# Audio tower kernel: one channel matrix built a step later, and the second half of the position sum moved into the next step

## What was changed

On GpSimd, LC of group k+1 was made in step k, behind QN of group k+1. Now LC of group k is made in step k, still behind QN of group k+1. On PE, `add_products(k, 1)` stood at the end of step k, behind the first convolution half of group k+1; it now stands in step k+1 between the two halves of `up`. On ACT, the first half of the GELU now stands ahead of the copy of psY to YC. No operation is added or removed.

```diff
-            def spread_out(g):
-
-                pool.wait_ge(ls_ready, sum(g >= first for first in LAMBDA[:3]))
-                wait_from_one(pool, yc_done, g - 1)
-                pool.tensor_tensor(LC[:, g % 2], LS[:, GB * DK * g:GB * DK * g + GB * DK].unsqueeze(2).broadcast_to([128, GB * DK, NH]),
-                                   K[:, K_MB:K_MB + NH].unsqueeze(1).broadcast_to([128, GB * DK, NH]), ALU.mult).then_inc(lc_ready, 1)
-
...
-                if k == 0:
-                    spread_out(0)
-                if on(k, 1, NG - 1):
-                    spread_out(k + 1)
+                if on(k, 0, NG):
+                    pool.wait_ge(ls_ready, sum(k >= g for g in LAMBDA[:3]))
+                    wait_from_one(pool, yc_done, k - 1)
+                    pool.tensor_tensor(LC[:, k % 2], LS[:, GB * DK * k:GB * DK * k + GB * DK].unsqueeze(2).broadcast_to([128, GB * DK, NH]),
+                                       K[:, K_MB:K_MB + NH].unsqueeze(1).broadcast_to([128, GB * DK, NH]), ALU.mult).then_inc(lc_ready, 1)
                 if k == 0:
                     pool.wait_ge(v_ready, 5)
                     gs = slice(4, G8)
                     pool.tensor_tensor(VC[:, gs, 3:6], three_shifts(gs), VC[:, gs, 0:3].bitcast(f32), ALU.subtract).then_inc(v_ready, 1)
-                    spread_out(1)
...
+                if on(f, 0, NG):
+                    gelu(f, 0)
                 if on(g, 0, NG):
                     act.wait_ge(sum_done, 2 * g + 2)
                     wait_from_one(act, ht_done, g - 1)
                     act.activation(YC[:, g % 2], psY[:, :, 0:S], ACT.Copy).then_inc(yc_ready, 1)
                 if on(f, 0, NG):
-                    gelu(f, 0)
                     gelu(f, 1)
...
                 if on(f, 0, NG - 1):
                     up(f, 0)
+                if on(g, 0, NG):
+                    add_products(g, 1)
+                if on(f, 0, NG - 1):
                     up(f, 1)
...
                 if on(k + 1, 0, NG):
                     conv(k + 1, 0)
-                if on(k, 0, NG):
-                    add_products(k, 1)
```

## The program it belongs to

```python
h = tok(x, W, b)                              # path signatures of depth 4, 64 x 63 tokens, 128 features
# attention, on the layer norm of h; B=64, T=63, 8 heads, DK=16
q = bn(x @ Wq + bq).reshape(b, H, DK, t)
k = softmax((x @ Wk + bk).reshape(b, DU, DK, t))
v = bn(x @ Wv + bv).reshape(b, DU, DK, t)
lam_c = einsum('bukt,buvt->bkv', k, v)
Yc = einsum('bhkt,bkv->bhvt', q, lam_c)
lam_p = relu(conv3x3(v, Wpos))
Yp = einsum('bhkt,bkvt->bhvt', q, lam_p)
h = h + (Yc + Yp).reshape(b, H * DK, t).transpose(0, 2, 1) @ Wout + bout
# feed forward, on the layer norm of h: 8 experts, the best one for each token, and a shared part
y = sum_e comb[n, e] * (silu(xf @ w1[e].T) * (xf @ w3[e].T)) @ w2[e].T
h = h + y + gelu(xf @ sw1.T) @ sw2.T
```

## Where the time went without the edit

| | before |
|---|---|
| median of 3 runs | 603.23 us |
| profiled execution, own time | 604.21 us |
| its span | 602.4 us |
| mean granted clock of TensorE | 0.985 |
| PE busy | 571.7 us (95%) |
| DVE busy | 453.1 us (75%) |
| ACT busy | 254.0 us (42%) |
| POOL busy | 250.0 us (41%) |

### Profiler output for the unedited kernel

How to read it: one execution, slowest core, us unless ns; L and a number is a source line. 1 busy time by engine, 2 the same in 40 slices (tenths; PEclk the granted TensorE clock), 3 DMA queues, 4 the chain that set the end, 5 groups by cost and what they waited for, 6 DMA issues and landing times. The chain is left out here.

```text
span 602.4 us, 14214 instructions
## 1 busy us (share of the span) xinstructions
PE 571.7 (95%) x4404; PEld 475.0 (79%) x4404; DVE 453.1 (75%) x1248; ACT 254.0 (42%) x626; POOL 250.0 (41%) x268
## 2 busy tenths in 40 slices
PE   2999999999999999999999999999999899999993
PEld 0678887888888888888666788888888788888882
DVE  6789989879999999997675688888898364444441
ACT  3433232323333333332033565665655545555541
POOL 3634332325545554461024256555563233333332
PEclk9999999999999999999999899999999799999997
DMA  8504455366655665545655544444320413222200
GB/s 299 53 2 138 132 179 179 103 204 213 196 175 172 204 213 180 174 149 173 190 120 138 144 109 119 119 100 102 91 59 19 116 58 86 74 65 67 66 32 1
DMA packets 108758, 75.50 MB, mean 125 GB/s; under 512 B 48112, under 2 KB 103063, under 8 KB 108704
## 3 DMA queue, kind: packets, MB, share of 16 engines
q1 hardware_dynamic: 103212, 68.00, 39.9%
q0 software_dynamic: 3296, 6.27, 3.3%
q10 hardware_dynamic: 2196, 0.53, 0.5%
HBM read 25.99 MB, written 49.33 MB: 125 GB/s over the span
## 5 line engine op out<-in xcount | busy, mean ns | idle before, releaser
L556 DVE SCALAR_TENSOR_TENSOR Z<-PSC,Vt,Z 126x128 f32<-126x128 f32 x224 | 78.6, 351 | 8.7 <-PE PSC L687 0.9
L1240 DVE SCALAR_TENSOR_TENSOR P<-PSC,QN 128x1024 f32<-128x1024 f32 x64 | 75.2, 1216 | 12.1 <-PE PSC L1410 9.0
L687 PE MATMUL PSC<-Wh,Ah 128*126 128x512 f32 x256 | 77.6, 425 | 0.2 <-ACT AT L428 0.2
L687 PE MATMUL PSC<-Wl,Ah 128*126 128x512 f32 x256 | 70.0, 395 | 0.7 <-DVE Wl L522 0.7
L687 PE MATMUL PSC<-Wh,Al 128*126 128x512 f32 x256 | 70.2, 396 | 0.0
L343 POOL TENSOR_TENSOR INCl<-INC,INCh 126x512 fp32r<-126x512 f32 x31 | 39.8, 1283 | 72.1 <-ACT INCh L421 72.1
L790 POOL DMA_INDIRECT out_h<-LC,KVH x39 | 37.9, 971 | 70.4 <-DVE LC L829 67.4
L847 PE MATMUL PSC<-W1h,IM 128*128 x156 | 59.6, 423 | 0.3 <-issue 0.2
L687 PEld LDWEIGHTS PSC<-Wl,Ah 128*126 128x126 f32 x256 | 47.6, 186 | 12.9 <-issue 1.1
L687 PEld LDWEIGHTS PSC<-Wh,Al 128*126 128x126 f32 x256 | 48.1, 188 | 12.1
L461 ACT ACTIVATE XT<-PS 128x126 f32<-128x126 f32 x32 | 8.9, 278 | 106.9 <-PE PS L734 106.9
(11 more groups left out here) (226 smaller groups left out, 1315.1 us busy)
## 6 DMA issues: line engine op xcount, KB each, us to landing
routed<-nobody SPq DMA_DIRECT2D x30, 1170.0 KB, 5.4
KVH<-routed SPq DMA_DIRECT2D x39, 130.0 KB, 2.1
IM<-v_pad SPq DMA_DIRECT2D x124, 36.0 KB
WRW<-in_w SPq DMA_DIRECT2D x16, 256.0 KB, 3.2
R<-h_rows SPq DMA_DIRECT2D x16, 129.9 KB
W1l<-in_wsig SPq DMA_DIRECT2D x4, 512.0 KB, 7.9
W<-in_w SPq DMA_DIRECT2D x8, 256.0 KB, 3.4
q_raw<-QS SPq DMA_DIRECT2D x32, 63.0 KB
```

What stands on the lines that cost most here:

```text
L556: ins = dve.scalar_tensor_tensor(Z[:, u], psU[h][:, d], sc, Z[:, u], ALU.mult, ALU.add)
L687: ins = pe.matmul(out, a, w, start=(n == 0), stop=(n == len(turn) - 1))
L1240: dve.scalar_tensor_tensor(P[:, b], psC[u], 0.0, QN[:, g % 2, b:b + 1].broadcast_to([128, DK, SP]), ALU.max, ALU.mult).then_inc(p_ready, 1)
```

## A guess before measuring

PE was taken to bound the middle stage, so its waits add to the end: 603.2 + 6.6 (late LC) + 2.4 (changes between kinds of matmul) = 612.2 us. The prediction was 612.0 us, range 608.0 to 615.5.

## Timing with the edit

New time over old: 1.0101, so slower.

The changed kernel takes 608.65 us (median of 6 executions, 606.78 to 611.93) against 603.0 us for the kernel before beside it (599.64 to 606.73). The ratio is 1.0101, with a 95% interval of 1.007 to 1.0132: slower by about 6 us. Every ratio in this text leaves out slow executions, those more than 1.5% above the fastest of their kernel (1 of 23 of the changed kernel), so it can differ by about 0.1% from the ratio of the medians beside it.

What follows compares the result with a forecast made beforehand.

Steps and rivals of the forecast that it cites:

- the late LC: Middle stage, odd steps 3 to 13: PE stands still 1.1 us for LC, six times, 6.6 us in all.
- the order: PE, some 15 steps: one more change between kinds of matmul, about 0.2 us each, estimated at 2.4 us.
- just in time: Copy to YC ends 1.53 us after the sum's first load; second half of up keeps PE until about 1.7 us.
- the moved sum gives PE nothing to win: Position sum on PE: moving it gains nothing, since PE hardly waited for the products.
- The rival: DVE's choose comes earlier relative to PE, LC is in time, about 602.5 us; chance of no change within 0.2%: 0.04.

## Afterwards

### Why the prediction was right, and the gain that it missed

The forecast was 612.0 us (608.0 to 615.5), slower; the kernel took 608.65 us. Its main reason holds, and its sum is more than 3 us too high.

**The main cause: LC comes late in six odd steps.** The prediction said that LC of a group, made in the same step in which PE reads it and behind two QN operations, would be late where GpSimd is held by choose, by 1.1 us in six steps, 6.6 us in all. With this part of the change alone the kernel took 609.62 us against 603.67, a ratio of 1.0112 (1.0065 to 1.0158), and PE's wait in front of the product with LC made a pair of steps 1.10 us longer. With LC put back early and everything else as changed, it took 602.56 us, a ratio of 0.9996 (0.997 to 1.0023). In the changed kernel the wait is 0.9 us rather than 1.1, 5.4 us in six steps. The new order delays PE by 0.2 us between the end of choose, which lets GpSimd begin, and the product with WO ahead of LC's reader: QN began 1.03 us ahead of that product in the kernel before (347.37 and 348.40) and 1.23 us ahead in the changed one (345.06 and 346.29). The terms for the late LC and for the order overlap, and adding them counted 1.2 us twice.

**A step later isn't enough to be late; the place in the list decides.** GpSimd works through its list in order. The Trainium skill states it (PSUM — Partial Sum Buffer, Engine vs sequencer instructions): the queues of ScalarE, VectorE and GpSimdE are strict FIFO. The trace agrees within 0.03 us: in step 3 of the changed kernel the two QN operations began at 345.06 and 345.82 and took 0.68 and 0.73 us, and LC began at 346.52. With LC ahead of QN in the same step, LC was ready 0.59 us before PE took it, and the kernel took 604.46 us, a ratio of 1.0018 (0.999 to 1.0047), so no change is shown.

**The new order costs 0.2 us a step.** Forecast were 2.4 us for the additional change between kinds of matmul, 0.2 us in each of some 15 steps, called the least certain term; 15 times 0.2 are 3.0 us, so that sum was wrong by 0.6. With LC early a pair of steps took 18.54 us instead of 18.15, so 0.39 us in two steps and 2.7 us in seven pairs. With the new order used only from the third step on, the kernel took 606.37 us against 603.67, a ratio of 1.0046 (1.0015 to 1.0077), 2.8 us. (0.3 us of that is the wait for YC in step 2 that only this kernel has.) The place is visible in the starts of PE's matmuls. First the kernel before, where twelve matmuls of `up` stand in a row in front of the product with WO, then the changed one, where the sum stands between six and six:

```profile
356.26 0.39 PE L1432 MATMUL PS<-X2h,S1h 128*128 128x252 f32 x1
...
357.75 0.60 PE L1491 MATMUL PS<-WO,YC 128*126 128x128 f32 x4
```

```profile
354.04 0.38 PE L1426 MATMUL PS<-X2h,S1h 128*128 128x252 f32 x1
...
354.93 1.08 PE L1412 MATMUL PS<-P,K 128*32 128x128 f32 x32
...
355.94 0.39 PE L1426 MATMUL PS<-X2h,S1h 128*128 128x252 f32 x1
...
356.75 0.60 PE L1488 MATMUL PS<-WO,YC 128*126 128x128 f32 x4
```

The twelve in a row take 1.49 us from the first to what follows them, the two halves 0.89 and 0.81, together 1.70. That is 0.21 us more, the whole price of the order in a step. The Trainium skill has a rule that bears on it (TensorEngine Tiling (Array Packing), Key Properties): changing the tiling mode drains TensorE. The trace agrees in that the time stands where the kind changes, between `up` with all 128 columns of the array and the sum with 32; whether it is a drain isn't shown. The copy to YC, forecast to be just in time, was: it ended at 346.12, 0.17 us before the loads of the product with WO.

**The step that failed: "the moved sum gives PE nothing to win".** That was read from the steady steps and is true there. It is false in step 1. There the sum stood in front of the last product for lam_c, and ACT, whose list has the copy of that product ahead of the copy to YC, came to YC late. With the sum behind the product, PE waits 0.50 us for YC instead of 0.91. That is 0.4 us; the seven profiles show 0.91 where the sum stands at its old place (three) and 0.49 or 0.50 where it was moved (four). The rest goes with the granted clock, which stayed high more often, 0.992 or more on average in 6 of 12 executions against none of 17; at a like clock the two kernels agree within 0.4 us (600.4 and 600.8 us where it was 0.992 or more, 604.7 and 604.6 us below). With this one sum moved and nothing else the kernel took 602.3 us against 604.44, a ratio of 0.9963 (0.9936 to 0.999): 2.2 us won, where the prediction had zero. The trace of the kernel before shows the 0.91 us; the prediction took the steady step for every step and never asked what the move did in the first.

The sum as measured, in pieces of the runs: 5.4 us of waits for LC, 2.7 us of order, less 2.2 us in the first steps, 5.9 us. The ratio of 1.0101 is 6.1 us. With the clock left out, so with 0.4 us for the first steps, the pieces are 7.7 us. The executions with a mean clock of 0.992 or more agree with that: 608.1 us (15 of the changed kernel) against 600.8 (5 of the kernel before), 7.3 us.

In the two profiled executions the books close too. The six pairs from step 2 to step 14 cost 7.8 us (QN's starts, 336.58 to 445.18 before, 334.10 to 450.46 after). The way from the first product with LC to the first product of the router took 12.86 us instead of 14.83, which gives 2.0 us back, and another 0.5 us of lead was there before it. That leaves 5.3 us, and the spans differ by 5.4. Of the 2.0 us only 0.4 are the shorter wait: with LC made late and nothing else changed, in an execution at the full clock, the same way took 13.25 us, so the other 1.6 are the clock, which fell in the profiled execution of the kernel before and not in that of the changed one.

The rival was that choose would come earlier relative to PE, so that LC is in time and the time stays. Its first half was right: choose did come earlier relative to PE, by 0.2 us. But 1.1 us were needed, and LC stayed 0.9 us late in the same six steps.

### What to carry to other kernels

On an engine that executes its list in order, put what is due soonest first, and make a small operand one step ahead where a buffer allows it: the same LC operation cost nothing early, nothing in front of QN, and 6.6 us behind it. Judge a move in a software pipeline separately in its first steps; here a sum moved everywhere lost 0.2 us in each steady step and won 2.2 us in the very first one, 0.4 of them by the shorter wait and the rest through a clock that was more often full, so moving it only there is the better kernel (602.3 us against 604.44). Don't slip a matmul of another shape into a run of equal ones without need.

### What the hardware showed unexpectedly

TensorE's granted clock fell to the lower of its two levels for some microseconds between 326 and 338 us in four of seven profiled kernels, though the longest wait of its matmuls between 316 and 337 us was 0.91 us in the list of waits. Before the fall the engine ran small products (16 rows or 32 columns) with two or three short waits between them. The three others did much the same, one of them with the 0.91 us too, and kept the full clock. An execution with a fall is slower: from the first product with LC to the first of the router it was 12.86 us in the changed kernel, without a fall, and 17.22 us in the kernel that makes LC ahead of QN, where the sum took 1.94 us from 326.70 on. The profile's table by stretches shows 330 to 334 us, first in the changed kernel, then in that one (the number after the POOL column is the granted clock):

```profile
330.00:334.00 4.00, 3.73 (x55) 2.53 (x51) 3.29 (x9) 2.43 (x5) 0.58 (x1) 1.00 0.71 217
```

```profile
330.00:334.00 4.00, 4.00 (x38) 3.17 (x41) 2.70 (x10) 2.36 (x5) 0.00 (x0) 0.50 0.65 227
```

The clock is granted at 1.00 (2.4 GHz) in one and at 0.50 (1.2 GHz) in the other, where PE is busy all of the time and gets less done.

Whether it falls is partly chance. Kernels in which the first second-half sum was moved had a mean granted clock of 0.992 or more in 32 of 57 executions, kernels in which it stood at its old place in 10 of 64. That the shorter wait is the reason isn't shown; within the first group the kernel with LC ahead of QN, which also starts QN of group 1 later, had it in only 3 of 10. What the clock is worth can be read from the kernel before: its 5 executions at 0.992 or more took 600.8 us on average, the 24 others, with a mean clock of 0.984, 605.2. Two kernels that differ by less than that are best compared beside their clocks.
